# A fused graph and mixture-of-experts network: TensorE exercised before the first loads, the last pair of groups routed inside the expert stage, and the last stage's pieces reordered

**Profiler page.** The page is one execution under the profiler, slowest core; times in us unless marked ns, Lnnn a source line. Parts: engine busy times, 40 slices in busy tenths (PEclk is TensorE's granted clock), DMA queues, the critical chain, the costliest instruction groups (busy, mean ns, idle before and its releaser), DMA issues.

```text
span 940.6 us, 26223 instructions
## 1 busy us (share of the span) xinstructions
PE 843.4 (90%) x8143; PEld 708.0 (75%) x8144; DVE 708.6 (75%) x2427; ACT 577.4 (61%) x1446; POOL 459.8 (49%) x611
## 2 busy tenths in 40 slices
PE   4989699999898668999999999996899999899987
PEld 4777588888787568999999999994565655655644
DVE  4778779999877668777777778884787886787643
ACT  2667568777766444566556556664576676576652
POOL 4568323878887777665565565673121211211200
PEclk9999999999999679999999999998899999899999
DMA  9900000111111143234422225212011121120000
GB/s 221 252 11 1 2 2 5 46 42 41 39 46 48 46 109 97 70 88 116 97 57 62 63 57 151 63 52 65 1 47 55 36 68 35 34 67 12 12 23 23
DMA packets 77302, 55.57 MB, mean 59 GB/s; under 512 B 28354, under 2 KB 71319, under 8 KB 77063
## 3 DMA queue, kind: packets, MB, share of 16 engines
q1 hardware_dynamic: 67527, 36.40, 15.5%
q0 software_dynamic: 8416, 17.38, 5.5%
q10 hardware_dynamic: 1248, 0.46, 0.2%
HBM read 31.59 MB, written 22.63 MB: 58 GB/s over the span
## 4 chain that ended last, share of the span: by engine, by line
PE 38%; DVE 6%; issue 4%; SPq 2%; ACT 2%; DMA 1%; POOL 0%; DVEq 0%; ACTq 0%; POOLq 0%
PE d_ps L1421 12%; PE d_ps L1429 6%; PE e_ps L1988 5%; PE e_ps L2063 3%; PE e_ps L1992 3%; PE e_ps L2061 2%; PE e_ps L2019 2%; PE e_ps L2080 1%; DVE e_st L1619 1%; PE e_ps L2070 1%; DVE e_e2g L1844 1%; PE d_ps L1412 1%; DVE x L1835 1%; SPq L1386 1%; DVE e_mv L1625 1%
## 5 line engine op out<-in xcount | busy, mean ns | idle before, releaser
L1421 PE MATMUL d_ps<-d_rT,d_ws 128*128 128x128 f32 x1620 | 207.6, 279 | 3.0 <-ACT d_ws L1454 2.5
L1421 PEld LDWEIGHTS d_ps<-d_rT,d_ws 128*128 128x128 f32 x1620 | 194.5, 194 | 5.8 <-ACT d_rT L1452 3.1
L1323 POOL DMA_INDIRECT rows<-d_y,d_home x135 | 132.8, 984 | 104.5 <-DVE d_home L1486 74.3
L1025 POOL DMA_INDIRECT rows<-b_flat,b_slot x112 | 111.1, 992 | 32.5 <-issue 30.9
L1429 PE MATMUL d_ps<-w,d_hid 128*128 x810 | 113.5, 277 | 0.9 <-DVE d_hid L1499 0.9
L1495 DVE SCALAR_TENSOR_TENSOR d_u<-d_th,d_ps 128x384 f32<-128x384 f32 x135 | 74.8, 554 | 48.5 <-ACT d_th L1460 47.3
L1447 ACT ACTIVATE d_y<-d_ps 128x128 f32<-128x128 f32 x135 | 37.4, 277 | 117.7 <-PE d_ps L1429 106.0
L1632 POOL TENSOR_SCALAR e_minus<-e_mv 128x4 f32<-128x4 f32 x32 | 7.7, 241 | 206.0 <-DVE e_mv L1625 205.9
L1429 PEld LDWEIGHTS d_ps<-w,d_hid 128*128 128x128 f32 x810 | 102.0, 193 | 1.6 <-issue 1.6
L1641 ACT ACTIVATE e_z<-x,e_shift,e_rstd 128x128 f32 (+1 forms) x128 | 52.7, 483 | 45.8 <-POOL e_shift L1637 45.8
L1499 DVE SCALAR_TENSOR_TENSOR d_hid<-d_u,d_ps 128x384 f32<-128x384 f32 x135 | 74.7, 554 | 5.4 <-PE d_ps L1421 0.3
(11 more groups left out here) (295 smaller groups left out, 2026.1 us busy)
## 6 DMA issues: line engine op xcount, KB each, us to landing
d_rows<-rows SPq DMA_DIRECT2D x135, 65.0 KB
e_got<-rows SPq DMA_DIRECT2D x16, 512.0 KB, 3.9
out<-x SPq DMA_DIRECT2D x16, 256.0 KB, 2.3
w<-in_w SPq DMA_DIRECT2D x1, 2728.0 KB
rows<-d_y,d_home POOLq DMA_INDIRECT x135
rows<-b_flat,b_slot POOLq DMA_INDIRECT x128, 2.4
masked<-in_nodemask SPq DMA_DIRECT2D x16, 128.0 KB
adj<-in_adj SPq DMA_DIRECT2D x8, 128.0 KB
```

The source lines that it names most:

```text
L1025: eng.indirect_dma_start(c.routed, bass.IndirectOffsetOnAxis(ap=slot[:, par, k, t:t + 1], axis=0), flat[:, par, t, :], None).then_inc(scat ...
L1323: eng.indirect_dma_start(c.dram["rows"], bass.IndirectOffsetOnAxis(ap=home[:, g % (2 * U):g % (2 * U) + 1], axis=0), y[:, q, :], None).the ...
L1421: m = eng.matmul(out[:, cols], ws[:, b, k, cols], rT[:, b], start=True, stop=True)
```

**Old kernel.**

| | before |
|---|---|
| median of 3 runs | 939.64 us (937.9 to 942.42) |
| the profiled execution's own time | 942.39 us |
| its span, first to last instruction | 940.6 us |
| TensorE matmuls busy | 843.4 us, 90% |
| VectorE busy | 708.6 us, 75% |
| ScalarE busy | 577.4 us, 61% |
| GpSimd busy | 459.8 us, 49% |
| mean granted TensorE clock | 0.965 |

**Task.**

```python
x = x + gnn0(layernorm(x), adj)        # degree-normalised graph convolution, softplus
x = x + ffn0(layernorm(x))             # attention, then 8 experts
x = x + gnn1(layernorm(x), nodemask, adj)   # masked attention over adj-weighted similarities
x = x + ffn1(layernorm(x))             # shared MLP + 4 experts, top 2 by gate

# in ffn0, after causal attention over each graph's 64 rows:
probs = softmax(flat @ router_w.T)
tp, ti = top_k(probs, 2); tp = tp / (sum(tp) + 1e-9)
out = sum over e of weight_e * ((silu(flat @ w1[e].T) * (flat @ w3[e].T)) @ w2[e].T)
# in ffn1:
h = relu(relu(x @ sW1 + sb1) @ sW2 + sb2) @ sW3 + sb3            # shared
o_e = relu(relu(x @ eW1[e] + eb1) @ eW2[e] + eb2) @ eW3[e] + eb3  # 4 experts
y = h + the two experts of the largest gates, weighted by a softmax of those two gates
```

**Modification.** Three parts. TensorE runs 18 bf16 matmuls of ones before the first degrees and 15 more after the first group's transposes (their results are overwritten); the column sums and `degrees` move to other rounds, and the waits for the weights to later instructions. The routing of the last pair of groups leaves the attention stage: `route` and its parts are now reached from the expert stage, where `choose_last` runs one step per slot from slot 2 on, the rank matmul at slot 15, `place_last` behind it, the counts at slot 27, then `late_plan`; the last 16 scatters go out in every second slot from slot 26. More slots are unrolled, and `early_slots` comes right after `early_sums`. In the last stage TensorE, ScalarE and VectorE take their pieces in another order.

```diff
@@ first stage, tensor
+            summed = [None, 3, 6, 7]
+            def busy(count):
+                for _ in range(count):
+                    eng.matmul(nb_ps[:], c.ones16[:], c.ones16[:].unsqueeze(1).broadcast_to([P, GT, P]), start=True, stop=True)
...
                 if isinstance(i, int) and i == 0:
+                    busy(18)
                     degrees(0)
-                if isinstance(i, int) and i == 1:
-                    eng.wait_ge(c.weights_in, c.weights_count)
-                    eng.wait_ge(w_ok, 2)
...
                     m.then_inc(zT_ok, 1)
+                    if isinstance(g, int) and g == 0:
+                        busy(15)
                     eng.wait_ge(adj_ok, g + 1)
...
+                if isinstance(i, int) and i in summed:
+                    load = summed.index(i)
+                    eng.wait_ge(dchain, 9 * min(load, 2) - 7)
+                    degrees(load)
@@ attention, vector, gpsimd and tensor: the last pair is left out
-                if live(g) and q % 2 == 1:
+                if live(g, G - 1) and q % 2 == 1:
                     eng.wait_ge(s.lg_ok, g + 1)
-                    route(g, 0, normalise, q // 2)
+                    route(eng, g, 0, normalise, q // 2)
...
                 if isinstance(i, int) and i == EARLY_AT:
                     c.early_sums(eng)
+                    c.early_slots(eng)
...
-            eng.wait_ge(s.slot_ok, G)
-            c.count_rows(eng)
@@ experts
-    UNROLLED, TAIL, EXP_AT = 48, 39, 40
+    UNROLLED, TAIL, EXP_AT = 64, 39, 54
+    RANKED_AT, COUNTED_AT, SENT_AT = 15, 27, 26
...
-        for n in range(7):
-            c.last_rows(eng, n)
...
-            if 7 <= 7 + g < 16:
-                c.last_rows(eng, 7 + g)
-            if g == 11:
+            if g >= SENT_AT and g % 2 == 0 and (g - SENT_AT) // 2 < 16:
+                c.last_rows(eng, (g - SENT_AT) // 2)
+            if g == SENT_AT + 2 * 16 + 1:
                 c.all_rows(eng)
...
-        c.read_counts(eng)
+        def between(n):
+            slot()
+
         slot()
         slot()
+        c.choose_last(eng, between)
+        while at[0] < RANKED_AT + 3:
+            slot()
+        c.place_last(eng, between)
+        while at[0] < COUNTED_AT + 3:
+            slot()
         c.late_plan(eng, slot)
@@ last stage, vector: turns of the scores and of the output's addition among the gate's steps
-                if turn[0] == 3 and live(g):
+                if turn[0] == 6 and live(g):
...
-                if turn[0] == 6 and live(g):
+                if turn[0] == 10 and live(g):
                     eng.wait_ge(s.out_done, g + 1)
```

More of the change, by code:

```diff
@@ L270, in body @@
                     eng.tensor_copy(adjT[:, b], adjT_ps[:]).then_inc(adjT_ok, 1)
+                if isinstance(i, int) and i in begin:
+                    degrees(begin.index(i))
                 if isinstance(i, int) and i == G:
@@ L415, in body @@
                 if live(g):
+                    if isinstance(g, int) and g == 0:
+                        eng.wait_ge(w_ok, 2)
                     eng.wait_ge(xnT_ok, g + 1)
@@ L424, in body @@
                     m.then_inc(w_done, 1)
[L425 to L431, removed]
             run(eng, body)
@@ L655, in attention @@
         EARLY_AT = G + 2
-        plan(c, far, sem, ps[:, 3, 448:448 + NE], ps[:, 7, 0:NE])
+        plan(c, far, sem, ps[:, 3, 448:448 + NE], ps[:, 3, 456:456 + NE])
         def shifted(eng):
@@ L800, in attention, with route, step, wide @@
         c.first_roots, c.second_roots, c.first_rows = first_roots, second_roots, first_rows
+        def route(eng, g, part, between, par=None):
+            base, count = (g - 1) // 2 * STEPS, [FIRST_STEPS * part]
+            def step(instruction):
+                count[0] += 1
+                instruction.then_inc(s.chain, 1)
+                between(count[0] - FIRST_STEPS * part - 1)
+                eng.wait_ge(s.chain, base + count[0])
+            tiles = bass.ds((g - 1) * GT, TB)
+            o1, o2 = c.o1[:, tiles, :], c.o2[:, tiles, :]
+            rev = c.tab[:, T_REV:T_REV + NE].unsqueeze(1).broadcast_to([P, TB, NE])
+            def wide(a):
+                return a.unsqueeze(2).broadcast_to([P, TB, NE])
+            if part == 0:
+                choose(eng, g, step, o1, o2, tiles, rev, wide, par)
+                assert count[0] == FIRST_STEPS
+            else:
+                place(eng, g, step, o1, o2, tiles, par)
+                assert count[0] == STEPS
@@ new lines, in choose @@
+        def choose(eng, g, step, o1, o2, tiles, rev, wide, par):
+            step(eng.tensor_reduce(m1[:, tiles], lg[:, tiles, :], AX, ALU.max))
+            step(eng.tensor_tensor(ra[:], lg[:, tiles, :], wide(m1[:, tiles]), ALU.is_equal))
+            step(eng.tensor_tensor(ra[:], ra[:], rev, ALU.mult))
+            step(eng.tensor_reduce(km[:], ra[:], AX, ALU.max))
+            for k in range(2):
+                need(eng, scattered[2 * par + k], 32 * (g - 2 * par - 1))
+            eng.tensor_copy(flat[:, par, :, D], c.tab[:, T_HOME:T_HOME + T][:, tiles])
+            eng.tensor_scalar(flat[:, par, :, D + 1], km[:], -1.0, float(NE), ALU.mult, ALU.add)
+            step(eng.tensor_tensor(o1, ra[:], wide(km[:]), ALU.is_equal))
+            step(eng.scalar_tensor_tensor(rb[:], o1, NEG, lg[:, tiles, :], ALU.mult, ALU.add))
+            step(eng.tensor_reduce(m2[:, tiles], rb[:], AX, ALU.max))
+            step(eng.tensor_tensor(rb[:], rb[:], wide(m2[:, tiles]), ALU.is_equal))
+            step(eng.tensor_tensor(rb[:], rb[:], rev, ALU.mult))
+            step(eng.tensor_reduce(km[:], rb[:], AX, ALU.max))
+            step(eng.tensor_tensor(o2, rb[:], wide(km[:]), ALU.is_equal))
+            step(eng.tensor_tensor(m16[:], o1, o2, ALU.add))
+            eng.tensor_tensor(ra[:], o1, o2, ALU.add).then_inc(s.rank_in, 2)
@@ new lines, in place @@
+        def place(eng, g, step, o1, o2, tiles, par):
+            eng.wait_ge(s.rank_got, g + 1)
+            eng.wait_ge(s.rank_in, g + 1)
+            step(eng.tensor_reduce(km[:, 0:NE], ra[:].rearrange("p t e -> p e t"), AX, ALU.add))
+            step(eng.tensor_tensor(c.cum[:], c.cum[:], km[:, 0:NE], ALU.add))
+            step(eng.tensor_copy(c.cum16[:], c.cum[:]))
+            step(eng.tensor_tensor(ra[:], rank[:], o1, ALU.mult))
+            step(eng.tensor_reduce(c.place[:, 0, tiles], ra[:], AX, ALU.add))
+            step(eng.tensor_tensor(ra[:], rank[:], o2, ALU.mult))
+            step(eng.tensor_reduce(c.place[:, 1, tiles], ra[:], AX, ALU.add))
+            for k in range(2):
+                need(eng, scattered[2 * par + k], 32 * (g - 2 * par - 1))
+            eng.tensor_copy(slot[:, par], c.place[:, :, tiles]).then_inc(s.slot_ok, 2)
@@ new lines, in read_ranks, with ranks @@
+        def read_ranks(eng, g):
+            eng.wait_ge(s.rank_done, g + 1)
+            if isinstance(g, int) and g == EARLY_GROUPS + 1:
+                c.read_early(eng)
+            eng.tensor_tensor(rank[:], rank_ps, c.tab[:, T_REGION:T_REGION + NE].unsqueeze(1)
+                              .broadcast_to([P, TB, NE]), ALU.add).then_inc(s.rank_got, 2)
+        def ranks(eng, g):
+            eng.wait_ge(s.rank_in, g + 1)
+            need(eng, s.rank_got, g - 1)
+            if isinstance(g, int) and g == EARLY_GROUPS + 1:
+                c.count_early(eng)
+            eng.matmul(rank_ps, c.low16[:], m16[:], start=True, stop=False)
+            for k in range(1, TB):
+                eng.matmul(rank_ps[:, k:TB, :], c.ones16[:], m16[:, 0:TB - k, :], start=False, stop=False)
+            eng.matmul(rank_ps, c.ones16[:], c.cum16[:].unsqueeze(1).broadcast_to([P, TB, NE]),
+                       start=False, stop=True).then_inc(s.rank_done, 2)
@@ L802, in vector, with choose_last, place_last @@
+        def choose_last(eng, between):
+            route(eng, G - 1, 0, between, (G - 1) % U // 2)
+        def place_last(eng, between):
+            route(eng, G - 1, 1, between, (G - 1) % U // 2)
+        c.choose_last, c.place_last = choose_last, place_last
+        c.read_last = lambda eng: read_ranks(eng, G - 1)
+        c.rank_last = lambda eng: ranks(eng, G - 1)
+        c.slot_ok = s.slot_ok
         def vector(eng):
@@ L804, in vector @@
             sin = c.tab[:, T_SIN:T_SIN + HD].unsqueeze(1).unsqueeze(1)
[L805 to L865, removed]
@@ L891, in body @@
                 g = i - 5
[L892 to L897, removed]
+                if live(g, G - 1) and q % 2 == 0:
+                    read_ranks(eng, g)
                 g = i - 5
-                if live(g) and q % 2 == 0:
-                    route(g, 1, ahead, (q - 1) % U // 2)
+                if live(g, G - 1) and q % 2 == 0:
+                    route(eng, g, 1, ahead, (q - 1) % U // 2)
                 else:
@@ L1003, in gpsimd, with roots_of_rows @@
             eng.wait_ge(c.a_x_ok, G)
+            def roots_of_rows(g, b):
+                eng.wait_ge(s.ssq_ok, g + 1)
+                alone(eng, c.passed)
```

(109 more changed lines are left out.)

30 lines of the change are left out of this document (9 added, 21 removed).

**Outcome.** Run time went down by 2.5%.

The kernel after the change takes 916.40 us, the median of 4 runs (914.83 to 917.34), against 939.61 us before (937.9 to 942.42): a ratio of 0.9746, 95% interval 0.973 to 0.9763, 23 us faster. The two profiled executions lie at opposite ends of their spreads (942.39 and 914.83 us), so their spans, 940.6 and 913.0 us, differ by 27.6 us, some 4 us more than the medians.

A forecast was written before the change was run, and what follows sets the result against it. The prediction took TensorE to set the pace wherever the change acts and summed savings of 4 us (start), 7.5 and 3 us (middle) and 6 us (last stage) to 20.5 us, so 919 us, range 907 to 932 us.

The forecast's parts named there:

- The way to the slower side: Last stage and GpSimd's stores: late gate's chain (20 us), 6 us more stalls, other savings lost; about 945 us; slower given 0.06.
- The start, forecast 4 us: First stage: TensorE begins at half rate; full rate would save about 6.5 us, of which 4 us were counted.
- TensorE sets the pace wherever the change acts: Start, middle and last stage: TensorE bounds each, idle or slow there; the three savings add up to 20.5 us.
- The last pair's routing, forecast 7.5 us at the first slot and 3 us later: Attention to experts: routing among slots lets the first transpose follow the last logits, 7.5 us; spreading scatters saves 3 us.
- What I feared: Expert slots from 26 on: spread scatters still meet mask passes and the plan's long operations, so only 3 us counted.
- The last stage, forecast 6 of the 15.3 us of waits: Last stage: moved work fills TensorE's waits before the attention product (9.5 us) and output product (5.8 us); 6 us counted.
- The discount to 6 us: Last stage: later output and VectorE addition may end the gate's chain after TensorE's last matmul; 6 of 15.3 us counted.

**Why the prediction was right, and where its terms were not.**

The main cause of the 23.2 us is the last stage's new order: with the old order of its three engines put back, and all else as after the change, the kernel took 931.99 us against 916.40 us, 15.6 us more. The second is the routing of the last pair among the experts' slots: with it put back the kernel took 928.41 us, 12.0 us more. The runs of these two kernels overlap (930.27 to 934.72 and 925.5 to 935.19 us), so the times alone don't rank the parts; the traces do, one of each, whose spans are 15.9 and 10.7 us longer than after the change. The start gives 1.0 to 2.0 us by the traces. Undone one by one, the three add up to about 29 us, some 6 us more than the whole; that is at the edge of the runs' scatter, and whether the parts overlap isn't shown.

I forecast 919 us, in a range of 907 to 932 us, and 916.40 us lies in it. That the sum came so near is in part luck: the start was priced 2 to 3 us too high and the last stage 9.6 us too low, and the shortfall that this leaves is masked because the parts, undone one by one, add up to more than the whole. The way to the slower side, a gate's chain 1.5 us late in each of 13 rounds and stores stalled by 6 us more, was summed wrongly: 945 us is the forecast plus these 26 us, so it keeps the savings that its words call lost; without them it would be about 966 us. Neither happened: after the change TensorE waited for the gate's parts 0.6 us in all.

**The start, forecast 4 us.** I said that TensorE sets the pace wherever the change acts, took its half rate for what holds the first groups back, and the warm-up for its cure. This step failed. The half rate was real, the price wasn't: without the 33 matmuls of ones the kernel took 916.90 us, the same. TensorE waits for VectorE there. The third group's product started at 29.62 us without the warm-up and at 29.61 us with it, after waits of 0.45 and 2.07 us for VectorE's scaling of that group. The stage's end came 1.9 us earlier all the same, in the trace with the warm-up and in the one without. The timelines put that down to the column sums of the second load, moved behind the second group's transposes, so that VectorE got that group at 20.4 instead of 25.2 us; this edit wasn't tried alone.

The Trainium skill, page "TensorE: Matmul & The Clock Gate", section "What's actually happening", says that TensorE's array runs at 1.2 or at 2.4 GHz and that recent activity releases the higher one. The traces agree with two levels: the eight matmuls of the second group's product took 1.92 us without the warm-up and 1.06 us with it in the kernel after the change. That the warm-up holds the higher one they don't bear out: in another kernel with the same 33 matmuls that product took 1.91 us. Nor did the higher rate shorten the stage, which wasn't waiting for this engine.

**The last pair's routing, forecast 7.5 us at the first slot and 3 us later.** This step was right: routing the last pair held the first slot back, and sixteen scatters crowded into the first slots stalled the stores. With the routing put back the first slot came 6.9 us later and the last slot 10.2 us later, so 3.3 us more. What I feared, that the scatters, spread over later slots, meet GpSimd's passes over the mask and VectorE's second plan, happened on a smaller scale: a stall of 6.2 us at slots 13 to 19 went away, and 3.9 us were lost at slots 40 to 61, where ScalarE waited 4.3 us for a store.

**The last stage, forecast 6 of the 15.3 us of waits.** I priced only TensorE's waits before the attention product and before the output product, 15.3 us, and counted 6 of them. Here the term was mis-sized: 15.6 us. The two waits fell to 6.1 us, so they gave 9.2 us; the rest lay outside them, 4.2 us of it in TensorE's rate (busy for 253.2 instead of 257.4 us in the last stage for the same instructions). The discount to 6 us had a reason, that VectorE's addition of the output would come later and the gate's chain end after TensorE's last matmul of the round. That does happen with VectorE's old turns, its places among the gate's steps: with them put back alone TensorE waited up to 0.5 us a round for the gate's parts and a round took 16.24 us. The change had moved the addition from turn 6 to turn 10, and with that a round took 15.91 us. I had read the turns in the diff as an effect of the change and not as what prevents the wait. Against the kernel with the old last stage, after allowing for the 1.1 us by which that one entered the stage later, the trace of the new order gains about 4.6 us in the first nine rounds, 3.0 us in the round in which the engines leave their loop, 3.9 us in the next five and 3.1 us behind them. In the round of the 3.0 us the granted clock was 0.51 and 0.81 in two stretches of 5 us with the old order and 1.00 with the new one, after waits of 2.81 and 2.38 us. In part that is luck of the trace: in two other kernels with the new order the clock fell there as well, after waits of 2.35 and 2.65 us, though to 0.66 in one such stretch only, and the round took 19.86 and 20.24 us instead of 19.13 us (22.15 us with the old order). I hadn't counted this round at all, and why the clock falls in one trace and not in another isn't shown.

**Which engine's order it was.** I had argued from TensorE's waits alone, and that step failed. With TensorE's new order and the other two engines' old one the kernel took 930.08 us and a round 16.51 us, against 16.67 us with all three old: the wait for the copied attention was exchanged for one for ScalarE's relus. With TensorE's old order and the other two new it took 1001.52 us, 85 us more than with all three new. ScalarE then stood 6.6 us in front of the first expert's relu, whose matmul came late on TensorE; a normalisation and the gate's exponential behind it waited too, and VectorE's gate steps up to 5.0 us for the exponential. The pieces on the three engines are one order, written in three lists.

The Trainium skill, page "PSUM — Partial Sum Buffer", section "Engine vs sequencer instructions", says that the queues of ScalarE, VectorE and GpSimd are strictly first in, first out. The trace of that slow run agrees: a normalisation that had no wait of its own started only after the 6.6 us.

**What to carry to other kernels.**

A wait in the list of an in-order engine is filled only if the engines that feed the filling work are reordered with it: write down, for each piece, at which point of the round each engine reaches it, and move the piece on all of them. A round of 16.67 us fell by 0.16 us with TensorE's list alone, by 0.43 us with TensorE's and ScalarE's and by 0.76 us with all three, and grew to 20 us and more with ScalarE's and VectorE's but not TensorE's. Before a slow engine is warmed up or made faster, look at who releases the next wait; here 33 warm-up matmuls bought nothing that the runs can tell from scatter, and moving ten column sums behind four transposes is what the timelines show in their place.

**What the runs showed of the hardware.**

The granted clock of a stretch and the durations in it can disagree early in a run. In the kernel before the granted clock is given as 1.00 for 15 to 20 us, where eight 128x128 matmuls took 1.92 us; at 29 us the same took 1.06 us. The durations are the better witness there.

After the change TensorE fell back to half rate soon after the warm-up. The last matmuls of ones ended by 13.2 us, waits of 2.11 and 0.71 us followed; the eight matmuls at 16.41 us still took 1.13 us, those at 17.38 us 1.72 us, and the granted clock was 0.76 from 15 to 20 us.

A wait's length alone didn't decide the clock behind it. In the last stage, in the same round of different kernels, the granted clock stayed at 1.00 after a wait of 2.38 us and fell to 0.66 over 5 us after one of 2.35 us. The round took 19.13 us in the first and 19.86 us in the second, so the cost of a wait was not the wait alone.
